# A new order of all engines, with TensorE's work grouped by tile shape, and the mask added by four products of 32 columns

**Profiler page.** One profiled execution on the slowest core, in us unless ns is written; L12 is line 12 of the kernel. 1 busy time (PEld: TensorE's weight loads), 2 busy tenths in 40 slices (PEclk: granted clock), 3 DMA queues, 4 the chain that ended last, 5 costly groups with the idle time before them and its releaser, 6 DMA issues. The chain is left out here.

```text
span 2250.5 us, 60055 instructions
## 1 busy us (share of the span) xinstructions
PE 2167.2 (96%) x23184; PEld 1228.8 (55%) x23184; DVE 1473.9 (65%) x3292; ACT 1268.8 (56%) x2454; POOL 1456.3 (65%) x1438
## 2 busy tenths in 40 slices
PE   8999999995799999999999999999999999999995
PEld 3555555553465556555556556556556555555552
DVE  5556565554876667676667667667667667767651
ACT  5656666562455655565655556655556555566551
POOL 3344443334786777778777787777877778777740
PEclk9999999997899999999999999999999999999996
DMA  1000000002445544446444554444544455444430
GB/s 61 6 1 6 1 6 1 1 1 80 122 105 132 137 121 116 107 111 161 120 100 111 131 139 118 108 120 113 150 117 102 121 129 140 107 118 109 106 82 21
DMA packets 217689, 204.86 MB, mean 91 GB/s; under 512 B 31682, under 2 KB 210880, under 8 KB 217408
## 3 DMA queue, kind: packets, MB, share of 16 engines
q1 hardware_dynamic: 217408, 201.04, 35.2%
HBM read 83.53 MB, written 13.63 MB: 43 GB/s over the span
## 5 line engine op out<-in xcount | busy, mean ns | idle before, releaser
L684 POOL TENSOR_TENSOR T<-T 128x512 f32<-128x512 f32 x384 | 490.0, 1277 | 59.0 <-DVE T L679 57.4
L736 POOL TENSOR_TENSOR T<-T,RB 128x512 f32<-128x512 f32 x384 | 480.0, 1283 | 15.1 <-DMA RB<-norms 15.1
L658 PE MATMUL bank<-XT,WQK 128*128 128x256 f32 x1536 | 436.0, 408 | 23.3 <-DVE T L679 15.7
L770 PE MATMUL bank<-WU,XT 128*32 128x512 f32 x3072 | 414.5, 599 | 0.7
L664 ACT ACTIVATE SQ<-bank 128x512 f32<-128x512 f32 x384 | 229.6, 598 | 318.7 <-PE bank L658 316.8
L832 POOL TENSOR_TENSOR PL<-PL,RIL 128x512 f32<-128x512 f32 x192 | 201.3, 1049 | 315.4 <-DVE RIL L825 315.4
L658 PEld LDWEIGHTS bank<-XT,WQK 128*128 128x128 f32 x1536 | 268.0, 193 | 226.5 <-DVE T L679 99.0
L413 POOL TENSOR_SCALAR PR<-PR,RI 128x512 f32<-128x512 f32 x256 | 173.9, 692 | 312.3 <-DVE RI L354 312.3
L678 DVE TENSOR_TENSOR T<-bank,TAB 128x512 f32<-128x512 f32 x384 | 263.0, 685 | 145.9 <-ACT SQ L664 128.6
L777 ACT ACTIVATE U<-bank 128x512 f32<-128x512 f32 x384 | 228.4, 595 | 177.9 <-PE bank L770 176.7
L349 DVE CUSTOM_DVE_ANT_0 PR<-bank,causal 128x512 f32<-128x512 f32 x256 | 174.3, 682 | 199.3 <-PE bank L192 199.2
(11 more groups left out here) (110 smaller groups left out, 3104.3 us busy)
## 6 DMA issues: line engine op xcount, KB each, us to landing
RB<-norms SPq DMA_DIRECT2D x384, 128.0 KB, 3.2
KZ<-T SPq DMA_DIRECT2D x384, 128.0 KB, 3.0
QP<-T SPq DMA_DIRECT2D x192, 256.0 KB, 5.0
TAB<-rotary_dram SPq DMA_DIRECT2D x24, 512.0 KB, 5.9
norms<-RN SPq DMA_DIRECT2D x96, 128.0 KB, 1.7
WQK<-wqk_halves_dram SPq DMA_DIRECT2D x12, 512.0 KB, 4.5
WVS<-wv_turned_dram SPq DMA_DIRECT2D x29, 128.0 KB, 2.5
WOS<-wo_lanes_dram SPq DMA_DIRECT2D x29, 128.0 KB, 2.9
```

Of the source, the lines that this page charges most:

```text
L658: m = pe.matmul(b[:, ab * HALF:(ab + 1) * HALF], WQK[n % 3][:, i, ab, :], XT[s % 2][:, hf * HALF:(hf + 1) * HALF], start=True, stop=True)
L684: pool.tensor_tensor(t1, t1, T2[i % 2][:, ::-1, :], ALU.add).then_inc(l_rotated.sem, 1)
L736: pool.tensor_tensor(t1, t1, RB[:, i:i + 1, :].to_broadcast([P, 2, HALF]), ALU.mult).then_inc(l_scaled.sem, 1)
L770: i = pe.matmul(bank[1][h * WIN:(h + 1) * WIN, :], XT[s % 2][:, c0:c0 + WIN], WU[:, lp * HG + h, :], start=True, stop=True)
```

**Starting point.**

| what | value |
|---|---|
| median of 3 runs | 2256.76 us (2256.26 to 2259.25) |
| the profiled execution: time, span | 2252.58 us, 2250.5 us |
| mean granted TensorE clock over the span | 0.982 |
| busy over the span: PE, DVE, ACT, POOL | 2167.2, 1473.9, 1268.8, 1456.3 us |
| busy from 1160 to 1360 us (200 us): PE, PEld, DVE, ACT, POOL | 199.28, 117.19, 141.87, 117.29, 153.12 us |
| granted clock from 760 to 2160 us | 1.00 |
| idle time of PE from 560 to 2200 us, sum of the waits that the profile names | 28.9 us |
| starts of `pe_front` part 2 four slots apart | 1203.23 and 1271.04 us |

**Reference program.**

```python
x = x + dense_attention(layernorm(x), Wq, Wk, Wv, Wr)       # x: (4, 512, 128), 16 heads of 64
y = layernorm(x)
for i in range(6):
    y = attn_layer(shift_tokens(y), Wqkv[i], q_scale[i], k_scale[i], Wo[i]) + y
    y = ffn_layer(shift_tokens(y), ln_g[i], ln_b[i], W1[i], b1[i], W2[i], b2[i]) + y
x = x + y

def attn_layer(x, Wqkv, qs, ksc, Wo):
    q, k, v = split(x @ Wqkv)                     # 16 heads of 64
    q, k = l2norm(q) * qs, l2norm(k) * ksc
    q = q * cos * scale + rotate_half(q) * sin * scale
    k = k * cos / scale + rotate_half(k) * sin / scale
    # windows of 32 tokens; each looks at itself and at the window before
    mask = (it < jb) | (it > jb + 32) | (jb == -1)
    sim = where(mask, -max, 8 * q @ k.T)
    return softmax(sim) @ v @ Wo

def ffn_layer(x, g, b, W1, b1, W2, b2):           # inner width 341
    a, gate = split(layernorm(x) * g + b) @ W1 + b1
    return a * gelu(gate) @ W2 + b2
```

**Change tried.** The lists of all five engines are put in a new order, and the ranges of `k` are a slot longer at either end. In `pe_slot` the groups of 128\*128 shape (with the feed-forward ones) and those of 128\*32 stand together, in two runs of each per slot. In `pe_scores` the mask, one product of 128 columns, becomes four of 32 columns. In `act_slot` the third Gelu of a step comes one slot after the first two, with Ln and Exp between. The body of no other function is changed. The diff is cut to the mask, the lists of TensorE and ScalarE and one of the ranges:

```diff
--- before.py
+++ after.py
@@ -786,7 +786,9 @@
                 if half == 0 and t == 2:
                     pe.wait_ge(l_boundary.sem, l_boundary.at(s))
                 pe.wait_ge(l_shifted.sem, l_shifted.at(g - 1, half))
-                pe.matmul(sbk[:, :], identb[:, :], band[:, 0 if t == 0 else 1, :], start=True, stop=False, skip_group_check=True)
+                for w in range(4):
+                    r = slice(w * WIN, (w + 1) * WIN)
+                    pe.matmul(sbk[r, :], identb[:, r], band[:, 0 if t == 0 else 1, :], start=True, stop=False, skip_group_check=True)
                 for pl in range(4):
                     pr = 4 * half + pl
                     for w in range(4):
@@ -1034,147 +1036,143 @@
                 return v % 16 == 0 and 0 <= v // 16 < DEPTH
 
             def pe_slot(k):
+                if step_at(k - 9, LAST - 1):
+                    pe_ffn_up((k - 9) // 4, 3)
+                if here(k - 2):
+                    pe_turn_probs(*tile(k - 2), 0)
+                if step_at(k - 10, LAST - 1):
+                    pe_ffn_up((k - 10) // 4, 5)
+                if step_at(k - 8, LAST - 1):
+                    pe_ffn_up((k - 8) // 4, 1)
+                if hold_f(k + 2):
+                    pe_front(k + 2, 3)
+                if step_at(k - 9, LAST - 1):
+                    pe_ffn_up((k - 9) // 4, 4)
+                if half_at(k + 3):
+                    pe_turn_x((k + 3) // 2)
+                if step_at(k - 11, LAST - 2):
+                    pe_ffn_down((k - 11) // 4, 1)
+                if here(k - 2):
+                    pe_turn_probs(*tile(k - 2), 1)
+                    pe_u(*tile(k - 2), 2)
+                if here(k - 1):
+                    pe_scores(*tile(k - 1), 0)
+                if hold_f(k + 2):
+                    pe_square_sums(k + 2)
+                if here(k - 2):
+                    pe_u(*tile(k - 2), 3)
+                if here(k - 1):
+                    pe_scores(*tile(k - 1), 1)
+                if step_at(k - 3, LAST):
+                    pe_next_vo((k - 3) // 4)
+                if hold_f(k + 3):
+                    pe_front(k + 3, 0)
+                    pe_front(k + 3, 1)
+                if step_at(k - 7, LAST - 1):
+                    pe_ffn_turn((k - 7) // 4, False)
+                if step_at(k - 8, LAST - 1):
+                    pe_ffn_up((k - 8) // 4, 2)
+                if here(k - 1):
+                    pe_u(*tile(k - 1), 0)
+                if here(k - 2):
+                    pe_values(*tile(k - 2), 0)
+                    pe_values(*tile(k - 2), 1)
+                if here(k - 1):
+                    pe_u(*tile(k - 1), 1)
+                if step_at(k - 7, LAST - 1):
+                    pe_ffn_up((k - 7) // 4, 0)
+                if step_at(k - 10, LAST - 2):
+                    pe_ffn_down((k - 10) // 4, 0)
                 if hold_f(k + 3):
                     pe_front(k + 3, 2)
-                if here(k - 1):
-                    pe_turn_probs(*tile(k - 1), 0)
-                if step_at(k - 7, LAST - 1):
-                    pe_ffn_up((k - 7) // 4, 0)
-                if here(k - 1):
-                    pe_u(*tile(k - 1), 2)
-                if hold_f(k + 3):
-                    pe_front(k + 3, 3)
-                if half_at(k + 4):
-                    pe_turn_x((k + 4) // 2)
-                if step_at(k - 7, LAST - 1):
-                    pe_ffn_up((k - 7) // 4, 1)
-                if here(k - 1):
-                    pe_turn_probs(*tile(k - 1), 1)
-                    pe_u(*tile(k - 1), 3)
-                if step_at(k - 10, LAST - 2):
-                    pe_ffn_down((k - 10) // 4, 1)
-                if step_at(k - 9, LAST - 1):
-                    pe_ffn_up((k - 9) // 4, 5)
-                if step_at(k - 7, LAST - 1):
-                    pe_ffn_up((k - 7) // 4, 2)
-                if hold_f(k + 3):
-                    pe_square_sums(k + 3)
-                if here(k):
-                    pe_u(*tile(k), 0)
-                    pe_scores(*tile(k), 0)
-                if hold_f(k + 4):
-                    pe_front(k + 4, 0)
-                if step_at(k - 2, LAST):
-                    pe_next_vo((k - 2) // 4)
-                if here(k):
-                    pe_scores(*tile(k), 1)
-                if step_at(k - 7, LAST - 1):
-                    pe_ffn_up((k - 7) // 4, 3)
-                if step_at(k - 9, LAST - 2):
-                    pe_ffn_down((k - 9) // 4, 0)
-                if hold_f(k + 4):
-                    pe_front(k + 4, 1)
-                if here(k - 1):
-                    pe_values(*tile(k - 1), 0)
-                if step_at(k - 8, LAST - 1):
-                    pe_ffn_up((k - 8) // 4, 4)
-                if here(k - 1):
-                    pe_values(*tile(k - 1), 1)
-                if here(k):
-                    pe_u(*tile(k), 1)
-                if step_at(k - 6, LAST - 1):
-                    pe_ffn_turn((k - 6) // 4, False)
 
             def act_slot(k):
-                if hold_f(k + 4):
-                    act_square(k + 4, 1)
-                if step_at(k - 2, LAST):
-                    act_next_vo((k - 2) // 4)
                 if here(k):
                     act_exp(*tile(k), 1)
-                    act_keep_u(*tile(k), 1)
                 if step_at(k - 6, LAST - 1):
                     act_ffn_gain((k - 6) // 4)
+                    act_ffn_gelu((k - 6) // 4, 0)
+                if step_at(k - 7, LAST - 1):
+                    act_ffn_gelu((k - 7) // 4, 2)
                 if hold_f(k + 4):
                     act_square(k + 4, 2)
-                if step_at(k - 6, LAST - 1):
-                    act_ffn_gelu((k - 6) // 4, 0)
                 if here(k):
                     act_keep_probs(*tile(k), 0)
-                    act_keep_u(*tile(k), 2)
+                    act_keep_u(*tile(k), 1)
                 if hold_f(k + 4):
                     act_square(k + 4, 3)
+                if here(k):
+                    act_keep_probs(*tile(k), 1)
+                if step_at(k + 2, LAST):
+                    act_boundary((k + 2) // 4)
+                if here(k):
+                    act_keep_u(*tile(k), 2)
                 if step_at(k - 6, LAST - 1):
                     act_ffn_gelu((k - 6) // 4, 1)
-                if here(k):
-                    act_keep_probs(*tile(k), 1)
-                    act_keep_u(*tile(k), 3)
-                if step_at(k - 6, LAST - 1):
-                    act_ffn_gelu((k - 6) // 4, 2)
+                if step_at(k - 5, LAST - 1):
+                    act_ffn_scale((k - 5) // 4)
                 if half_at(k + 5):
                     act_keep_xt((k + 5) // 2)
                 if hold_f(k + 4):
                     act_guess(k + 4)
+                if step_at(k - 1, LAST):
+                    act_next_vo((k - 1) // 4)
+                if here(k):
+                    act_keep_u(*tile(k), 3)
+                if here(k + 1):
+                    act_exp(*tile(k + 1), 0)
                 if step_at(k - 4, LAST - 1):
                     act_keep_low((k - 4) // 4)
+                if hold_f(k + 5):
+                    act_square(k + 5, 0)
+                    act_square(k + 5, 1)
                 if here(k + 1):
                     act_keep_u(*tile(k + 1), 0)
-                if hold_f(k + 5):
-                    act_square(k + 5, 0)
-                if step_at(k - 5, LAST - 1):
-                    act_ffn_scale((k - 5) // 4)
-                if step_at(k, LAST):
-                    act_boundary((k) // 4)
-                if here(k + 1):
-                    act_exp(*tile(k + 1), 0)
 
...
@@ -1234,7 +1240,7 @@
             LAST = STEPS - 1
 
             def pe_layers_program():
-                for k in range(-7, TOTAL + 2):
+                for k in range(-8, TOTAL + 3):
                     pe_slot(k)
                 for part in range(2):
                     pe_ffn_down(LAST - 1, part)
```

More of the change, by code:

```diff
@@ L1121, in act_slot @@
                     act_keep_u(*tile(k + 1), 0)
-                if hold_f(k + 5):
-                    act_square(k + 5, 0)
-                if step_at(k - 5, LAST - 1):
-                    act_ffn_scale((k - 5) // 4)
-                if step_at(k, LAST):
-                    act_boundary((k) // 4)
-                if here(k + 1):
-                    act_exp(*tile(k + 1), 0)
-            def dve_slot(k):
[L1132 to L1152, removed]
-                if step_at(k - 7, LAST - 1):
[L1154 to L1166, removed]
@@ new lines, in dve_slot @@
+            def dve_slot(k):
+                if here(k - 2):
+                    dve_shift(*tile(k - 2), 1)
+                    dve_sums(*tile(k - 2), 0)
+                if hold_f(k + 2):
+                    dve_products(k + 2, 0)
+                if here(k - 2):
+                    dve_sums(*tile(k - 2), 1)
+                if hold_f(k + 2):
+                    dve_products(k + 2, 1)
+                if here(k - 3):
+                    dve_residual(*tile(k - 3))
```

(56 more changed lines are left out.)

**Estimate beforehand.** The prediction took TensorE to bound the layers, busy 199.28 of 200 us. From 2257 us it took 115 for fewer shape changes and added 24 for other engines: about 2166 us, range 2125 to 2225.

**After the run.** The edit saved 3.7% of the run time.

The new kernel takes 2176.3 us (median of 4 runs, 2171.04 to 2178.13) against 2256.51 us for the kernel before in the same runs: ratio 0.9633, 95% interval 0.9615 to 0.9652. It is 80 us faster.

The account below looks back on a forecast made before the run.

Parts of the forecast that it names:

- 0.33 us for one excursion: On TensorE, values split by a feed-forward product: going to the other tile shape and back costs 2.95 - 1.77 - 0.85 = 0.33 us.
- 115 us in the whole kernel: On TensorE: sixteen fewer excursions in four slots, 24 times, at 0.30 us each, save 115 us; slots last about 15.8 us.
- the mask in quarters costs no more: On TensorE: the mask should cost no more in quarters, since products of 32 columns run four abreast.
- The second term: On ScalarE, VectorE and GpSimd: 1 us per step charged for table loads, tight lists and higher load, 24 us in all.
- ScalarE's table loads: On ScalarE: two more loads of 1.28 us per step, in the way of the norms and the freeing of banks.
- the room on VectorE: VectorE's list from second maximum to first products must fit in about 5 us before the next projection, with little spare.
- GpSimd's load: On GpSimd, the fullest of the other engines: busy share goes from 77% to about 83%.
- Filling and draining stay about equal: At the kernel's start and end: no change, as the distance between projections and values is the same.
- The strongest way to the other side: Chains stall TensorE by more than 1.2 us every slot; 1.35 gives about 2271 us. Chance of slower by over 0.2%: 0.08.

**Why the prediction was right.**

The main cause of the gain is the number of changes of tile shape on TensorE, which before had no other limit in the layers. The prediction had read their price from one place, values split by a feed-forward product: 0.33 us for one excursion, that is to go to the other shape and back. It had counted 24 of them in four slots of the old list and eight in the new one, and forecast 0.30 us for each of the 16 saved, 115 us in the whole kernel. A clean step, four slots in which TensorE never waits, went from 67.81 to 62.65 us, 5.16 less, which is 0.32 us for each of the 16 and 124 us for 24 steps. By rows of both kernels the price is made of four parts: about 0.11 us at the end of a 32-column group (scores 0.99 instead of 0.87), 0.09 to 0.10 at the start of a 128-column one (a projection part 0.97 instead of 0.86), 0.09 at its end (0.53 instead of 0.44 for the turned probabilities) and 0.02 on coming back. With one part of the q/k projection moved to between two groups of 32 columns in every slot, one excursion more and the same work, a clean step grew from 62.65 to 64.13 us, 0.37 us for each of the four. With the new order alone, and the mask in one product, the kernel took 2196.3 us; with the quarters alone, in the old order, 2229.68; both together 2176.3, before 2256.51. In ratios to the kernel before, taken in the same runs, the order alone is 2.7% faster, the quarters alone 1.3%, both together 3.7%: the order brings about three quarters of the gain if it is counted without the quarters, and two thirds if it is counted on top of them. The 0.32 us is a mean. With quarters in both lists the order saves 12 excursions and 3.98 us of a clean step (66.63 to 62.65), 0.33 us each; a lone mask in the new order costs 1.95 us in eight places (64.60 less 62.65), 0.24 us each.

The sequence of loads fits it: within a shape the next group's weights load under the products before it (1216.63 us, its products from 1216.84), at a change they begin together with the group's first product (both at 1219.53). The Trainium skill, page "TensorE: Matmul & The Clock Gate", section "The mechanism", says that a weight load can be pulled ahead of running products if it goes to other row groups or to the background weight buffer, and then that such overlap was seen only between different row groups. Here the load at 1216.63 us runs ahead of its own group, during products that use the same 128 rows, so the trace is in line with the buffer and contradicts the "only"; the measurement decides. That a change of shape shuts this path is what the times show; the mechanism inside the array is not shown by any run.

The statement that the mask in quarters costs no more was right: four side by side take 0.22 us, the one product 0.32 between groups of 32 columns, of which 0.09 is the change of shape at its end by the rows above.

The second term, 24 us lost to chains on the other engines, was right in size over the inner steps by luck, for its cause was wrong. Had every step been a clean one, the 21 inner steps would have gained 21 times 5.16, 108 us; they gained 83 (mean step 68.02 to 64.06), so 25 were given back. Of these 17.5 are longer waits of TensorE (4.0 to 21.5 us); the rest lies in the same steps, 3.2 us of it in one in which the granted clock fell. The prediction had charged ScalarE's table loads, the room on VectorE and GpSimd's load, and nothing for SyncE and its transfers. The table loads did become more than forecast, six a step where before there were two and four were forecast; yet with all of them taken out the kernel took 2173.3 us and TensorE waited as before (21.1 us over the inner steps, 21.5 with them). The loads cost ScalarE 1.28 us each and the kernel nothing that shows. The Trainium skill, page "ScalarE: Activation LUTs", section "What ACT_TABLE_LOAD costs", gives 1283 ns for the load itself, and the trace has 1283 ns on the mean. Nor was it the length of VectorE's or GpSimd's own list: with three of the four reads of the norms left out and those lists as they are, no inner step has a wait.

What holds the step is a ring of SyncE, the transfers and GpSimd, which the new list of SyncE closes: scaling of one half's q or k on GpSimd, the re-layout transfers of it, then the read of the next norms, then the next scaling. It is gone around four times in a step. The timeline of all engines of the new kernel, cut to this, once around and into a wait of TensorE:

```profile
1188.29 0.79 SPq L910 DMA_DIRECT2D X2S<-X  x1
1189.12 0.73 SPq L911 DMA_DIRECT2D X2S<-X  x1
...
1190.81 5.02 POOL L736 TENSOR_TENSOR T<-T,RB 128x512 f32<-128x512 f32 x4 [2.88 <-DMA RB<-norms]
...
1191.60 4.75 SPq L722 DMA_DIRECT2D norms<-RN  x1
...
1196.46 3.69 SPq L749 DMA_DIRECT2D QP<-T  x4
...
1200.25 3.25 SPq L729 DMA_DIRECT2D RB<-norms  x4
...
1203.97 0.40 PE L791 MATMUL bank<-band,identb 128*32 128x512 bf16 x4 [0.96 <-issue]
```

and SyncE's own timeline beside it:

```profile
1179.97 5.21 SPq L755 DMA_DIRECT2D KZ<-T  x8
1185.29 2.90 SPq L729 DMA_DIRECT2D RB<-norms  x4
...
1213.18 5.60 SPq L755 DMA_DIRECT2D KZ<-T  x8
...
1244.23 5.21 SPq L755 DMA_DIRECT2D KZ<-T  x8
```

The re-layout KZ is issued until 1185.18 us, the norms are read behind it until 1188.19, they land and GpSimd scales from 1190.81 to 1195.83 us; the other re-layout, QP, goes out only then, until 1200.15, and the norms are read behind that. The re-layout of the queries has a median of 4.8 us from issue to landing, so the scores, which need it, start at 1203.97 us and the profile shows a wait of 0.96 us before them. GpSimd's timeline has the next three scalings:

```profile
1208.13 5.02 POOL L736 TENSOR_TENSOR T<-T,RB 128x512 f32<-128x512 f32 x4 [3.44 <-DMA RB<-norms]
...
1224.13 4.99 POOL L736 TENSOR_TENSOR T<-T,RB 128x512 f32<-128x512 f32 x4 [3.81 <-DMA RB<-norms]
...
1239.19 5.01 POOL L736 TENSOR_TENSOR T<-T,RB 128x512 f32<-128x512 f32 x4 [1.87 <-DMA RB<-norms]
```

All four wait for the norms, and the re-layouts, at 1196.46, 1213.18, 1229.14 and 1244.23 us, start 0.6 us or 0.02 to 0.03 us after the scaling has ended. So no turn of the ring has room to spare, from one KZ issue to the next but one in 64.26 us. The waits of GpSimd for the norms from 700 to 2000 us (us in total, times, longest), before and after:

```profile
POOL T L736 <- DMA RB<-norms: 10.3, 4, 3.0
```

```profile
POOL T L736 <- DMA RB<-norms: 189.6, 81, 4.2
```

In the old list the read stood ahead of the re-layout. One turn of the four has the shift in it as well, the two X2S transfers. What SyncE issues next ends its issue only about 6.5 us after theirs: the write of the norms at 1191.60 takes 4.75 us to issue instead of 0.34, and QP goes out behind it. This is the turn ahead of which TensorE waits, and the five of the 21 inner steps in which a rotary table is loaded there too hold 12.4 of the 21.5 us of waits. No run took the shift away, so its share stays open.

The test is the run with three of the four norm reads left out. SyncE's timeline there:

```profile
1156.10 5.21 SPq L758 DMA_DIRECT2D KZ<-T  x8
1161.41 0.54 SPq L732 DMA_DIRECT2D RB<-norms  x1
1162.05 0.78 SPq L913 DMA_DIRECT2D X2S<-X  x1
1162.89 0.72 SPq L914 DMA_DIRECT2D X2S<-X  x1
1169.75 0.33 SPq L725 DMA_DIRECT2D norms<-RN  x1
1171.07 3.65 SPq L752 DMA_DIRECT2D QP<-T  x4
1174.82 1.24 SPq L732 DMA_DIRECT2D RB<-norms  x1
```

The read takes 0.54 or 1.24 us instead of 2.90 or 3.25, GpSimd waits for norms for 0.3 us instead of 189.6, TensorE's waits in the inner steps are gone, each lasts 62.65 or 62.66 us and the kernel 2133.93 us. The write takes 0.33 instead of 4.75 us, for a reason of its own: it comes 6.1 us behind the shift there, and not 1.75. The same ring explains why one excursion more in every slot cost only 3 us: it lengthened TensorE's list to 64.13 us a step, just past the 64.06 that the ring gave, and TensorE's waits fell from 21.5 to 1.2 us. Leaving out reads also took traffic away (129 to 106 GB/s from 700 to 2000 us), so how much is SyncE's issue time and how much faster landing of the other transfers stays open.

"Filling and draining stay about equal" missed by 9 us in the direction of slower: the first `pe_next_vo` group comes at 628.95 us, before at 622.33, and the last step takes 61.77 us, before 59.58. The span adds up so: 83.2 us gained in the inner steps, less 6.6 for the later start, 1.7 for the first and last steps together and 0.8 behind the last group, is 74.1 us, 2250.5 less 2176.4.

The strongest way to the other side, chains that stall TensorE in every slot for more than the 1.2 us saved, did not come, since a mean step is 1.4 us longer than a clean one, 0.35 us a slot. It was near, though: putting the read of the norms ahead of the re-layout again, with nothing else changed, made the kernel 2406.31 us. There the re-layout KZ started 5.2 us after the write of the norms was issued, behind the landing of that write and the read.

**What to carry to other kernels.**

- Where TensorE is the limit and its groups differ in tile shape, count the changes of shape: here each there and back cost 0.24 to 0.37 us beside groups of 0.4 to 1.8 us. Grouping by shape, and giving a small product the shape of its neighbours, made this kernel 3.7% faster with no work left out.
- Compare a clean stretch with the mean one. Here they were 62.65 and 64.06 us: the difference shows the next limit, and while it stood, 1.48 us more of TensorE's own list in each step cost the kernel only 3 us.
- A transfer put behind another on the same issuing engine can close a ring that no busy share shows: SyncE waited for 488 of the 1300 us from 700 to 2000 us and GpSimd was busy for 81% of them, and yet their ring held the step.

**What the hardware did that was not expected.**

- The next transfer of SyncE after the two of the shift, be it a write of the norms or a rotary table, ended its issue 6.4 to 6.6 us after theirs, in every step but the last and in all eight kernels. In the new kernel the write of the norms at 1191.60 us, 1.75 us behind the shift, took 4.75 us to issue, and a rotary table at 1253.75, 0.04 us behind it, 6.48. Where three of the four norm reads were left out, the write came 6.1 us behind the shift and took 0.33 us. So the long issue belongs to the shift ahead of it, and not to the reads or to the size of the transfer that shows it; what holds it inside is not shown.
- Around a wait of 3.36 us ahead of 755.88 us, the granted clock from 745 to 765 us was 0.83 and that step lasted 69.88 us, 7.2 more than a clean one for 4.0 us of waits. TensorE had stood idle for those 3.36 us, and its products then ran for a while at the lower of its two levels, 1.2 GHz (the four mask products at 755.88 took 0.62 us instead of 0.40). Most of the other 3.2 us is that slower work: from the first mask to the second it took 5.50 us, against 2.81 in the slot from 1220.41 us.
